# Expert rows fetched two groups ahead, the last results copied by VectorE, TensorE's expert groups unrolled

**Trace summary.** The page is one execution under the profiler, slowest core; times in us unless marked ns, Lnnn a source line. Parts: engine busy times, 40 slices in busy tenths (PEclk is TensorE's granted clock), DMA queues, the critical chain, the costliest instruction groups (busy, mean ns, idle before and its releaser), DMA issues.

```text
span 382.0 us, 5954 instructions
## 1 busy us (share of the span) xinstructions
PE 333.1 (87%) x1772; PEld 275.5 (72%) x1774; DVE 302.8 (79%) x599; ACT 258.9 (68%) x517; POOL 217.1 (57%) x247
## 2 busy tenths in 40 slices
PE   2769899897999999999986999999979999997940
PEld 1647688665687788888876988889958787785720
DVE  4896876999978969879856778787858989975872
ACT  4945776664589687687754778677787686696730
POOL 5608696122677788777514344343306787777771
PEclk9987999999999999999998999999999999999995
DMA  4999400000011210212131566666454354456441
GB/s 146 331 333 398 169 2 0 0 3 27 21 55 51 82 52 22 91 50 83 50 103 49 174 210 203 184 208 189 153 168 111 102 147 124 127 126 147 134 129 56
DMA packets 41414, 45.92 MB, mean 120 GB/s; under 512 B 3828, under 2 KB 33140, under 8 KB 41388
## 3 DMA queue, kind: packets, MB, share of 16 engines
q1 hardware_dynamic: 36220, 32.94, 27.5%
q0 software_dynamic: 5168, 12.67, 11.6%
HBM read 23.46 MB, written 22.12 MB: 119 GB/s over the span
## 4 chain that ended last, share of the span: by engine, by line
POOL 35%; PE 26%; DVE 15%; issue 13%; ACT 4%; DMA 4%; SPq 1%; POOLq 0%; ACTq 0%; DVEq 0%
POOL slots_x L457 16%; POOL made L487 9%; POOL gy L487 8%; PE PS L496 6%; PE PS L497 5%; PE PS L498 5%; DVE mx L1009 4%; DVE pl L994 2%; DVE pl L1156 2%; PE PS L719 2%; PE PS L706 2%; PE PS L603 2%; PE PS L550 1%; POOL rows L448 1%; ACT xn L786 1%
## 5 line engine op out<-in xcount | busy, mean ns | idle before, releaser
L994 DVE TENSOR_TENSOR pl<-PS,ph 128x512 fp32r<-128x512 f32 x128 | 87.7, 686 | 27.9 <-ACT ph L861 27.3
L852 ACT ACTIVATE PS<-PS 128x512 f32<-128x512 f32 x128 | 74.8, 584 | 50.7 <-PE PS L498 49.0
L1009 DVE TENSOR_REDUCE mx<-PS 128x1 f32<-128x512 f32 x128 | 84.4, 682 | 8.7 <-PE PS L550 8.5
L861 ACT ACTIVATE ph<-PS 128x512 fp32r<-128x512 f32 x128 | 76.5, 598 | 12.1 <-PE PS L498 0.4
L457 POOL DMA_INDIRECT slots_x<-xn,posu x64 | 62.4, 975 | 19.8 <-issue 18.9
L550 PE MATMUL PS<-xT,gq 128*128 128x512 f32 x128 | 49.0, 421 | 7.8 <-DVE mx L1009 7.5
L496 PE MATMUL PS<-ph,rows 128*128 128x512 f32 x128 | 51.6, 403 | 4.3 <-DVE pl L994 4.3
L496 PE MATMUL PS<-gq,xT 128*128 128x512 f32 x128 | 52.6, 411 | 1.2 <-DVE pl L994 1.2
L498 PE MATMUL PS<-gq,xT 128*128 128x512 f32 x128 | 50.1, 391 | 0.0
L498 PE MATMUL PS<-ph,rows 128*128 128x512 f32 x128 | 50.1, 391 | 0.0
L497 PE MATMUL PS<-pl,rows 128*128 128x512 f32 x128 | 50.0, 391 | 0.0
(11 more groups left out here) (187 smaller groups left out, 688.0 us busy)
## 6 DMA issues: line engine op xcount, KB each, us to landing
slots_y<-yr SPq DMA_DIRECT2D x20, 512.0 KB, 3.1
slots_x<-xs SPq DMA_DIRECT2D x1, 5120.0 KB, 22.4
xy<-slots_x SPq DMA_DIRECT2D x20, 256.0 KB, 2.9
xn<-in_L_attn_x SPq DMA_DIRECT2D x8, 256.0 KB, 5.5
w_f<-in_L_ffn_Wgu SPq DMA_DIRECT2D x1, 2048.0 KB, 12.4
late<-in_L_ffn_Wgu SPq DMA_DIRECT2D x1, 2048.0 KB, 18.0
xs<-in_L_attn_x SPq DMA_DIRECT2D x8, 256.0 KB, 3.2
out_y<-made SPq DMA_DIRECT2D x7, 256.0 KB, 3.2
```

Source lines behind the costliest of these rows:

```text
L852: A(S[:, n % 3], S[:, n % 3], ACT.Exp).then_inc(exp_done, 1)
L861: A(ph[:, i % RING], S[:, n % 3], ACT.Copy).then_inc(s_hi, 1)
L994: v.tensor_tensor(dst, S[:, n % 3], high.bitcast(F32), ALU.subtract).then_inc(s_lo, 1)
L1009: v.tensor_reduce(mx4[:, a, c:c + 1], MX[:, n % 2], AX.X, ALU.max).then_inc(mx_free, 1)
```

**Old kernel.**

| what | us |
|---|---|
| median of 3 runs | 384.82 (382.81 to 548.46) |
| the profiled execution's own time | 383.69 |
| its span | 382.0 |
| stretch 205 to 280 (most of the expert groups): TensorE busy | 70.61 of 75.00 |
| same stretch: VectorE busy | 57.99 |
| same stretch: ScalarE busy | 56.08 |
| same stretch: GpSimd busy | 27.84 |
| one evicting copy of results on ScalarE (L937, 128x256), mean | 0.488 |

**Task.**

```python
xn = layernorm(x)                                    # x: 2 x 2048 x 128
# attention
s = xn @ W_spin.T + b_spin
energy = s @ W_J.T
scores = energy @ s.T / sqrt(128)
local = softmax(scores) @ s
attn = tanh(beta * (s + mean(s) @ W_global.T + local))
# mixture of experts: 16 experts, the best 2 of each token
logits = xn @ Wg.T + bg
w = softmax(top2(logits))
gu = xn @ Wgu[e] + bgu[e]                            # 128 -> 256
gate, up = min(gu[::2], 7), clip(gu[1::2], -7, 7)
ffn = sum over 2 experts: w_e * (((up + 1) * gate * sigmoid(1.702 * gate)) @ Wd[e] + bd[e])
out = x + attn + ffn
```

**Change tried.** The slot rows of group g+2, rather than g+1, are turned in step g, so a step's gate_up reads rows that were cut one step earlier; one group more is loaded ahead by the DMA queue, and its order of work is shifted accordingly. TensorE's loop over the middle groups is written out, and the four weight columns of a group are read into registers once, in the middle of the step before, where the old step read eight (four of its own and four of two groups before) at its start. The results of the last two groups are copied by VectorE instead of ScalarE (semaphore y_last), and TensorE computes three attention scores instead of two among the last groups' products. The loops of VectorE and of the DMA queue stay loops.

```diff
@@ -125,7 +125,7 @@
         pidx = sb("pidx", [P, 1], I32)
         eid = sb("eid", [P, 1], I32)
         eid_u = sb("eid_u", [P, 1], U32)
-        cols_of = sb("cols_of", [1, NG + 2, 8], I32)
+        cols_of = sb("cols_of", [1, NG, 4], I32)
 
         b_st = th[0:NE, 0:WC]
         ohb = xs[:, 1].rearrange("p a d -> p (a d)").bitcast(BF16)[:, 0:NT * NE]
@@ -184,7 +184,7 @@
         t_fill, t_hi, t_lo = sem("t_fill"), sem("t_hi"), sem("t_lo")
         gu_done, y_done = sem("gu_done"), sem("y_done")
         gate_ready, up_ready, ga_ready = sem("gate_ready"), sem("up_ready"), sem("ga_ready")
-        th_ready, au_ready, y_ready = sem("th_ready"), sem("au_ready"), sem("y_ready")
+        th_ready, au_ready, y_ready, y_last = sem("th_ready"), sem("au_ready"), sem("y_ready"), sem("y_last")
         gat = [sem(f"gat{k}") for k in range(NSB - 1)]
         gat_last, gat_half = sem("gat_last"), [sem("gat_half0"), sem("gat_half1")]
         x_added, both_added, parts_added, fin_ready = sem("x_added"), sem("both_added"), sem("parts_added"), sem("fin_ready")
@@ -232,11 +232,12 @@
 
             return range(-(-4 * j // 3), -(-4 * (j + 1) // 3)) if j < 12 else ()
 
         def rows_fill(g):
-            return g if isinstance(g, int) and g < 2 else 2 * g - 2
+            return g if isinstance(g, int) and g < 3 else 2 * g - 3
 
         def gated_fill(g):
-            return g + NG if isinstance(g, int) and g >= NG - 2 else 2 * g + 3
+            return g + NG if isinstance(g, int) and g >= NG - 3 else 2 * g + 4
 
         def bc(ap, shape, at):
             return ap.unsqueeze(at).broadcast_to(shape)
@@ -296,9 +297,7 @@
                 sp.wait_ge(eid_ready, 1)
                 sp.dma_start(eid_d, eid[0:NSLOT_TILES]).then_inc(eid_kept, 16)
                 sp.wait_ge(eid_kept, 16)
-                four = eid_d.rearrange("(o g a) z -> o g (a z)", o=1, a=4)
-                for at in range(2):
-                    sp.dma_start(cols_of[:, 2 * at:NG + 2 * at, 4 * at:4 * at + 4], four).then_inc(cols_in, 16)
+                sp.dma_start(cols_of[:], eid_d.rearrange("(o g a) z -> o g (a z)", o=1, a=4)).then_inc(cols_in, 16)
                 tokens_in(2)
                 tokens_in(3)
                 sp.wait_ge(b_found, 16)
@@ -325,19 +324,21 @@
                     sp.dma_start(xy[:, u], slots_x_v[:, bass.ds(4 * g + 8, 4)]).then_inc(xg_in[u], 16)
 
                 def results_out(g, u):
-                    sp.wait_ge(y_ready, 2 * g - 2)
+                    if isinstance(g, int) and g >= NG:
+                        sp.wait_ge(y_last, 2 * (g - NG) + 2)
+                    else:
+                        sp.wait_ge(y_ready, 2 * g - 2)
                     sp.dma_start(slots_y_v[:, bass.ds(4 * g - 8, 4)], yr[:, u]).then_inc(y_out[u], 16)
 
-                for g in range(3):
+                for g in range(4):
                     rows_in(g, g % 2)
                 with sp.Fori(1, NG // 2 - 2) as j:
-                    rows_in(2 * j + 1, 1)
+                    rows_in(2 * j + 2, 0)
                     results_out(2 * j, 0)
                     bias_in(2 * j, 0)
-                    rows_in(2 * j + 2, 0)
+                    rows_in(2 * j + 3, 1)
                     results_out(2 * j + 1, 1)
                     bias_in(2 * j + 1, 1)
-                rows_in(NG - 3, 1)
                 for g in range(NG - 4, NG + 2):
                     results_out(g, g % 2)
                     if g < NG:
@@ -607,7 +608,7 @@
                 k, j = divmod(i, TB)
                 b = k // CB
                 o = s_bank("X", i)
-                if MOE_AT <= i < MOE_AT + 2:
+                if MOE_AT <= i < MOE_AT + 3:
                     pe.wait_ge(up_ready, NG if s_no["X", i] % 3 == 2 else NG - 1)
                 if j == 0:
                     pe.wait_ge(cr_done, k + 1)
@@ -622,7 +623,8 @@
                 if j == 0 and k >= 2:
                     pe.wait_ge(o_kept, k - 1)
                 if j == 0 and k in (5, 6):
-                    pe.wait_ge(y_ready, 2 * NG)
+                    pe.wait_ge(y_ready, 2 * NG - 4)
+                    pe.wait_ge(y_last, 4)
                 if k == 0 and j % 4 == 0:
                     pe.wait_ge(row_l[0], j // 4 + 1)
                 if k == CB and j == 0:
@@ -654,7 +656,7 @@
 
             def step(i):
                 k, j = divmod(i, TB)
-                if not MOE_AT <= i < MOE_AT + 2:
+                if not MOE_AT <= i < MOE_AT + 3:
                     score(i)
                 if i in TURN_AT:
                     turn_tokens(TURN_AT[i])
@@ -685,11 +687,10 @@
 
             w_all = w2[:].rearrange("p s e n -> p s (e n)")
             wh2, wl2 = w_all[:, 0], w_all[:, 1]
-            columns_of = cols_of[:].rearrange("o g n -> o (g n)")
-
-            def experts_of(first, count):
+            def experts_of(g):
                 _, columns = nc.values_load_multi_w_load_instructions(
-                    columns_of[:, bass.ds(first, count)], engines=(mybir.EngineType.PE,), min_val=0, max_val=(NE - 1) * WC,
+                    cols_of[:, g], engines=(mybir.EngineType.PE,), min_val=0, max_val=(NE - 1) * WC,
                     skip_runtime_bounds_check_because="the chip's own list of experts")
                 return columns
 
@@ -712,7 +713,9 @@
                 gh, gl = gatedT[u]
                 for h in range(2):
                     o = O[:, h].rearrange("p (a s n) -> p a s n", a=2, s=2)
-                    if not (isinstance(g, int) and g == 0):
+                    if isinstance(g, int) and g == NG - 1:
+                        pe.wait_ge(y_last, h + 1)
+                    elif not (isinstance(g, int) and g == 0):
                         pe.wait_ge(y_ready, 2 * g + h - 1)
                     cols = [bass.ds(columns[2 * h + a] + F2, D) for a in range(2)]
                     for a in range(2):
@@ -728,42 +731,43 @@
 
                 return 8 * (g - u) + 16
 
-            def expert_step(g, u, rows=True, results=True):
-                columns = experts_of(8 * g, 8 if results else 4)
+            def expert_step(g, columns, rows=True, results=True):
+                u = g % 2
                 pe.wait_ge(t_lo, rows_fill(g) + 1)
-                gate_up(u, columns[0:4])
+                gate_up(u, columns[g])
                 if rows:
-                    turn_slots(1 - u, 0, g + 2)
-                turn_gated(g - 1, 1 - u, 1 if rows else 0)
+                    pe.wait_ge(t_lo, rows_fill(g + 1) + 1)
+                    turn_slots(u, 0, g + 3)
+                if g + 1 < NG:
+                    columns[g + 1] = experts_of(g + 1)
                 if results:
-                    down(g - 2, u, columns[4:8])
+                    pe.wait_ge(t_lo, gated_fill(g - 2) + 1)
+                turn_gated(g - 1, 1 - u, 1)
+                if results:
+                    down(g - 2, u, columns.pop(g - 2))
 
             values(MOE_AT - 2)
             values(MOE_AT - 1)
-            pe.wait_ge(cols_in, 32)
-            columns = experts_of(0, 4)
+            pe.wait_ge(cols_in, 16)
+            columns = {0: experts_of(0)}
             pe.wait_ge(w_lo, 4)
             pe.wait_ge(t_lo, rows_fill(0) + 1)
             pe.wait_ge(s_lo, s_no["X", MOE_AT - 1] + 1)
-            gate_up(0, columns)
+            gate_up(0, columns[0])
+            turn_slots(0, 0, 3)
             pe.wait_ge(e_free, e_no["F", 3, 1] + 1)
-            expert_step(1, 1, results=False)
-            expert_step(2, 0)
-            expert_step(3, 1)
-            with pe.Fori(2, NG // 2 - 1) as j:
-                expert_step(2 * j, 0)
-                expert_step(2 * j + 1, 1)
-            expert_step(NG - 2, 0)
-            expert_step(NG - 1, 1, rows=False)
-            columns = experts_of(8 * NG + 4, 4)
+            columns[1] = experts_of(1)
+            expert_step(1, columns, results=False)
+            for g in range(2, NG):
+                expert_step(g, columns, rows=g + 2 < NG)
             score(MOE_AT)
             pe.wait_ge(t_lo, gated_fill(NG - 2) + 1)
-            down(NG - 2, 0, columns)
-            turn_gated(NG - 1, 1, 1)
-            columns = experts_of(8 * NG + 12, 4)
+            down(NG - 2, 0, columns[NG - 2])
+            turn_gated(NG - 1, 1, 0)
             score(MOE_AT + 1)
+            score(MOE_AT + 2)
             pe.wait_ge(t_lo, gated_fill(NG - 1) + 1)
-            down(NG - 1, 1, columns)
+            down(NG - 1, 1, columns[NG - 1])
 
             for i in range(MOE_AT, STEPS):
                 step(i)
@@ -857,6 +861,8 @@
                     act.wait_ge(pv_done, i - RING + 1)
                 if MOE_AT <= i < MOE_AT + 2:
                     act.wait_ge(gu_done, NG - 1 + i - MOE_AT)
+                if MOE_AT + 2 <= i < MOE_AT + 4:
+                    act.wait_ge(y_done, 2 * (NG - 3 + i - MOE_AT))
                 act.wait_ge(exp_done, i + 1)
                 A(ph[:, i % RING], S[:, n % 3], ACT.Copy).then_inc(s_hi, 1)
 
@@ -938,23 +944,22 @@
```

(32 more changed lines are left out.)

**Estimate beforehand.** The prediction took GpSimd's gathers, waiting for the last results at TensorE's pace through the groups, as the bound. Its terms summed as 383.7 - 5.6 - 1.2 - 0.3 = 376.6 us; it forecast 376.8 us, range 373.0 to 381.5.

**Effect.** Run time went down by 2.5%.

The changed kernel takes 375.21 us (median of 10 runs; before 384.68 us in the same series). The ratio is 0.9752, with a 95% interval of 0.973 to 0.9774, so it is faster by 9.5 us. The range of 373.0 to 381.5 us holds it. The ratio leaves out slow runs, such as one of the changed kernel that took 388.59 us at a granted clock of 0.84.

The account below looks back on a forecast made before the run.

Parts of the forecast that it names:

- GpSimd's gathers set the end, and move with the last group's results: After the expert groups: GpSimd waits once, 10.7 us for the last results, so time falls as much as these land earlier.
- a group loses about 0.45 us at its seams: TensorE between last down matmul and next gate_up: seams of 0.89 and 0.36 us, about 0.9 us lost per pair.
- the two seams that the forecast took as typical: TensorE's two seams shown, 0.89 and 0.36 us from start to start, 0.17 us of each being the matmul itself.
- VectorE keeps a group from going much below 3.6 us: Expert groups: VectorE, 58 us busy in 75, limits the gain to 0.3 to 0.4 us a group over 17 groups.
- 1.2 us come back at the first groups: Ahead of group 2: TensorE's 1.22 us wait falls away, since that group's rows are already cut.
- the tail gives 0.3 us: Last groups: the 1.13 us wait for ScalarE's copy turns mostly into a wait for VectorE, worth 0.3 us.
- the loop's branch and the column reads hold the seam: TensorE's seam: besides the rows' low part, branch and column reads cause the loss; the change moves them out; no separate size.
- reading each column once takes something out of the seam: TensorE's seam: column reads move to the middle of a step, part of the 0.3 to 0.4 us a group.
- The feared stall for instructions of the written-out code: Rival: TensorE stalls about 1 us in half of 18 steps, time ends near 386 us; no chance of its own.
- the column reads stop TensorE in the middle of its steady steps: Rival: mid-step reads stop TensorE as long as at the seam, time near 386 us; no chance of its own.

**Why the prediction was right, and where its terms were off.**

**The main cause.** The time fell because TensorE no longer stops at the seams, between the last down matmul of one expert group and the first gate_up matmul of the next: from the first matmul of group 2 to the first attention score behind the groups it took 72.08 us before and 63.54 us after, 8.54 of the 9.7 us between the profiled spans. Two waits had ended at the seams at nearly the same time, and both had to go: the read of eight weight columns by TensorE's sequencer inside the loop (1.42 us each around 244 us in the trace before), and the low part of the slot rows from VectorE. With rows two groups ahead but TensorE's loop and its reads put back, the kernel took 383.84 us, a ratio of 1.0001 to before. With TensorE written out and the columns read once, but rows one group ahead, it took 380.69 us (0.9915). Both together give 375.21 us (0.9752). The effects do not add up because whichever wait is left ends the stop.

**That GpSimd's gathers set the end, and move with the last group's results: right.** The first gather starts at 277.95 instead of 288.38 us, 10.4 us earlier, and the span is 9.7 us shorter. GpSimd still waits only once, 11.0 us, for the last results.

**That a group loses about 0.45 us at its seams: right in size, in part by luck.** The 17 groups from group 3 on became 8.19 us shorter, 0.48 us a group. But the two seams that the forecast took as typical, 0.89 and 0.36 us, are those of the later turns; over all these groups the seams exceeded 0.17 us by 0.40 us on average. About 0.10 us more a group, which the forecast did not have, came from the second matmul after a stop, which started 0.22 us after the first instead of 0.12 us.

**That VectorE keeps a group from going much below 3.6 us, which cut the gain to 5 to 7 us: this is the step that failed.** The steady group takes 3.46 us, set by TensorE, which has no idle time left (busy for 20.00 us of the 20 from 210 to 230 us). VectorE's busy time, the third in this row of a window of the changed kernel (stretch, length, then busy us and instructions of TensorE, its weight loads, VectorE, ScalarE and GpSimd, then granted clock, DMA share, GB/s), is high, but not full:

```profile
203.00:266.00 63.00, 61.71 (x531) 61.10 (x530) 57.01 (x91) 53.50 (x123) 27.47 (x51) 1.00 0.66 202
```

57.01 of 63 us leave VectorE 6 us idle. The forecast counted 5.6 us for these groups, and they gave 8.19, or 8.54 with group 2. That is more than the whole difference between the 7.1 us that its terms add up to and the 9.7 us between the profiled spans. The forecast time of 376.8 us is 0.2 us off the sum of its own terms, 376.6, without a reason given; 375.21 were measured.

**That 1.2 us come back at the first groups: about right.** From the first matmul of group 0 to that of group 2 the time fell from 7.09 to 5.64 us, by 1.45. TensorE still waits there for GpSimd to release the rows, 1.25 us ahead of 201.75. Inside group 2 two effects that no term of the forecast had nearly cancelled, which is luck. In the kernel before, TensorE stood idle for 1.65 and then 1.22 us, and the granted clock fell to 0.50 from 204 to 207 us, so the twelve gate_up matmuls took 2.50 us; in the changed kernel the clock stayed at 1.00 and they took 1.40 us. Against that, the changed kernel waits 0.88 us for GpSimd in this group.

**That the tail gives 0.3 us: small, as forecast, and not from the copies' engine.** With the last copies put back on ScalarE the kernel took 374.30 us (0.9743, interval 0.9705 to 0.9782), no different from the change as a whole. From the score behind the groups to the first gather it took 11.95 us before and 11.84 us after, so the tail gave 0.11 us.

**That the loop's branch and the column reads hold the seam: right for the two together, and for neither alone.** With rows two groups ahead in all of them, the kernel took 383.84 us with the loop and reads of eight columns in it. It took 373.65 us (0.9734) with the loop kept and no column read inside it (all the loop's groups using one group's columns, so with other weights and the same work), and every seam in the loop was 0.17 us: the 0.2 us branch ran while queued matmuls still kept TensorE busy. And it took 374.91 us (0.9756) with the same reads of eight in written-out code. In the loop a read behind the branch begins later and lasts longer, 1.60 to 1.67 us against a median of 0.66 us; how much of that is the branch's doing is not shown.

**That reading each column once takes something out of the seam: not as such.** With eight columns still read at each step's start the written-out kernel, at 374.91 us, was as fast as the change as a whole. There nearly all reads are over before the queued matmuls are.

**The feared stall for instructions of the written-out code did not come.** All seams of the changed kernel from group 3 on are 0.17 us, with 0.25 MB on the larger instruction queue (q8) instead of 0.20. Nor did the column reads stop TensorE in the middle of its steady steps: they take 0.33 us there, and no idle time follows.

**What to carry to other kernels.**

When an engine pauses at the same place in every turn of a loop, look at its sequencer's own instructions (register reads, branches) as well as at the engine that the trace names as releaser: their start and length against the last matmul queued tell whether they are covered. Where two waits end a stop within a few tenths of a microsecond, take both away before judging either; here taking away the rows' wait alone gave nothing, and taking away the reads alone a third. A busy share on a second engine is no floor by itself: VectorE took a shorter period at 57 of 63 us.

**What the runs showed of the hardware that was not expected.**

- Reads of the same eight columns into registers differed in length by more than twice. With rows two groups ahead they took 0.59 to 0.85 us in written-out code (one of 16 took 1.46), and in the loop 1.60 to 1.67 us right behind the branch and 0.88 to 1.43 us elsewhere. Being in a loop is not enough to make one long: in the kernel before, the read of the loop's first step took 0.60 us and the first one behind the loop 1.46. In the loop with the read split, from its second step on, a read of four took 0.73 to 0.97 us at a step's start, among the down matmuls, and 0.33 us in the middle of the step. Why is open: the address comes from a register in both places, so that alone does not explain it, and no run separated the instructions just ahead of the read.
- With no column read in the loop, a taken branch of 0.215 us on TensorE's sequencer, with 0.06 us of register work behind it, cost the matmuls nothing: it ran 1.4 us ahead of the seam.
- Taking away a wait can lengthen the stop: with rows two groups ahead and the reads in the loop, the first seam of a turn rose from 0.89 to 1.5 us. The read began 0.7 us after the first down matmul of the step instead of 0.3 us, and took 1.6 us instead of 1.4.
